# Sixteen tile slots, a reordered seam and a closing sum by neighbouring rows in an attention-plus-experts kernel

## The chip, the cores and the metric

The kernel runs on one core of a Trainium2 chip. The metric is the time of the program on the device in microseconds (us), as the median of several runs. The engines are named as in the profile: PE (TensorE matmul; PEld its weight loads), DVE (VectorE), ACT (ScalarE), POOL (GpSimd) and SP (SyncE, which here issues most plain DMAs). An engine's name with a "q" behind it is its instruction queue.

## What is computed

Sixteen sequences of 128 tokens with 256 features pass through one transformer layer. The first half is an adapted projection (a weight with a low-rank adapter chosen per sequence) and causal attention with 16 heads, added to the input. The second half multiplies each sequence by a matrix chosen per sequence, routes each token to 4 of 16 experts, and adds the weighted expert results:

```python
x = x + attn(cond(x, W, A, Bm, scalings, itok_B_0_6), Wq, bq, Wk, bk, Wv, bv, Wo, bo)
h = einsum('bsi,bio->bso', x, W2[itok_B_0_15]) + b2[itok_B_0_15][:, None, :]
logits = h @ router_weight.T + router_bias
top_val, top_idx = top_k(logits, 4);  scores = softmax(top_val) scattered to 16 experts
gate, up = split(einsum('th,ehd->etd', h, gate_up_proj) + gate_up_bias)   # clipped at 7
y = einsum('etd,edh->eth', (up + 1) * gate * sigmoid(1.702 * gate), down_proj) + down_bias
x = x + (y * scores.T[:, :, None]).sum(0)
```

## The kernel before, in words

**Three phases.** An attention loop over 16 batches (one sequence each); a seam, in which the last batches end and the expert tiles begin; and a tile loop over NT = 79 tiles of 128 gathered rows, each for one expert. A closing sum adds two accumulators.

**The attention loop.** Each engine has its own `step(i, par, half)`, which interleaves scores and softmax of batch i, the projections of batch i+1 and the tail (output projection, second matrix, routing) of batch i-1. On PE `p_h` (L569) makes the adapted projection of batch i+1 into PSUM bank `M[1]`, waiting for `x1_done` and `v_done`; ACT copies it to `hT` (`evac`), and `p_qk` (L583) reads that. On DVE `logits` and `choose` (routing) stand ahead of `v_out`. POOL scatters each batch's rows to the DRAM tensor `x_sorted`, by expert (`scatter`, four indirect DMAs a batch), two batches later.

**The plan.** In DVE's step 14 the counts of the first 12 batches become a plan of the first 32 tiles (expert, block of rows): `tiles_of`, `running_count`, `experts_past`, `pick_expert`, `skipped`, `early_tile`, `in_range`, `left_of_early`. Two small matmuls put it on one row (PE's step 15, L710), and SP, PE and DVE load registers from it. The other 47 tiles are planned later, between tiles (`RANK_AT`, `COUNTS_AT`, `ROW_AT`: the tiles at which the last batch's ranks, the counts and the row of the plan come).

**The seam.** PE and DVE run a hand-written order of batch 15's tail and tiles 0 to 4, then `tstep(t)`. In PE's `tstep`: `xt(t+1)` transposes the rows of the next tile (L636), `down(t-3)` is the second expert product (L685), `ht(t-2)` a transposition (L654), `gate_up(t)` the first expert product (L643). On DVE: `gub`, `gclip`, `uclip`, `y_out(t-2)`, `glu`.

**Slots and queues.** A tile's rows lie in one of RING = 8 slots `xg` in SBUF. SP's `load(k)` fetches the eight tiles of group k; the load into a slot waits until the tile that was there has been added. POOL's `add(t)` adds tile t's rows to `out` (even t) or to `more_rows` (odd t) with an accumulating indirect DMA, each after the one two before it has landed. In POOL's order the scatter of batch 14 stands ahead of the first add; that of batch 15 stands between adds 9 to 12. SP's order after the loop is `load(1)`, eight stores of padding rows, `load(2)`, eight more, `load(3)`, then the wait for the second plan, and the rest.

**The closing sum.** When all adds have landed, SP loads `out` and `more_rows` in four stages of 512 rows (row b*128+p of a stage to partition p, so that a partition receives four separate rows of 1 KB), DVE adds each stage, and SP stores it to `out`.

Of the kernel before, what the change touches and what calls it, by code (L numbers as in the profile page):

```python
# [18 lines left out]
G = 4  # L19
# [18 lines left out]
RING = 8  # L38
# [5 lines left out]
STATIC = 2 * RING  # L44
PADROWS = 128
ACCS = 2
STAGES = 4
SB = B // STAGES


def adaln_attn_moe(nc: bass.Bass, a, out):

    ctx = ExitStack()
    with ctx:
# [122 lines left out]
        xg = [kMf[:, i * XW:(i + 1) * XW] for i in range(RING - 1)] + [WkT[:].rearrange("p c n -> p (c n)")[:, 0:XW]]  # L177
# [6 lines left out]
        stage = [We[:, i * 2 * SB * H:(i + 1) * 2 * SB * H].rearrange("p (a b h) -> p a b h", a=2, b=SB) for i in range(STAGES)]  # L184
# [5 lines left out]
        M = bank[6:8]  # L190
        GU = bank[0:2]
# [66 lines left out]
        def planned(engine, row, k, back, n, top):  # L258

            _, v = nc.values_load_multi_w_load_instructions(  # L260
                plan[0:1, bass.ds(k * RING + (row * PLAN_COLS + PLAN_AT - back), n)], engines=(engine,), min_val=0, max_val=top,
                skip_runtime_bounds_check_because="the plan keeps its numbers in this range")
            return v

        def experts_of(engine, k):

            v = planned(engine, 0, k, PLAN_AT, PLAN_AT + RING, E - 1)
            return lambda u: v[PLAN_AT + u]

        def tile_steps(eng, engine, first, full, hi, body):  # L270


            def eight(k):
                expert = experts_of(engine, k)
                for u in range(RING):
                    if not isinstance(k, int) or RING * k + u < hi:
                        body(k * RING + u, u, k, lambda back, u=u: expert(u - back))
            with eng.Fori(0, full - first) as j:
                eight(j + first)
            for k in range(full, (hi + RING - 1) // RING):  # L280
                eight(k)
# [9 lines left out]
        def _(sp):  # L291
# [55 lines left out]
            def load(k):  # L347
                v = planned(mybir.EngineType.SP, 1, k, 0, RING, TCOLS - 1)
                for u in range(RING):
                    if not isinstance(k, int) or RING * k + u < NT:  # L350
                        wait(sp, s_added[u % 2], k * (RING // 2 * 16) + (u // 2 - 3) * 16)
                        sp.dma_start(xg[u], x_tiles[bass.ds(v[u], 1)].rearrange("o p w -> (o p) w")).then_inc(s_loaded[u], 16)

            def pad_behind(lo, hi):

                _, v = nc.values_load_multi_w_load_instructions(
                    first_pad[0:1, lo:hi], engines=(mybir.EngineType.SP,), min_val=0, max_val=TCOLS * 128 - 128,
                    skip_runtime_bounds_check_because="a count is at most the rows kept for an expert less 128")
                for i in range(hi - lo):
                    sp.dma_start(x_sorted[bass.ds(v[i], 128)], a["pad_tile"]).then_inc(s_pads, 16)  # L360
# [4 lines left out]
            def step(i, par, half):  # L365
# [5 lines left out]
                if isinstance(i, int) and i == B - 1:  # L371
# [5 lines left out]
                    load(0)  # L377
# [23 lines left out]
            with sp.Fori(0, NT // RING - EARLY // RING) as j:  # L401
                load(j + EARLY // RING)
            load(NT // RING)

            by_stage = [r[0:ROWS].rearrange("(n b p) h -> n p b h", b=SB, p=128) for r in (out, more_rows)]
# [5 lines left out]
            for n in range(STAGES):  # L411
                sp.wait_ge(s_sum_done, n + 1)
# [1032 lines left out]
```

## Time and profile before

| what | us |
|---|---|
| runs of the kernel, median (range) | 555.56 (553.95 to 560.13) |
| the profiled execution, its own time | 555.19 |
| span of the trace in that execution (first to last instruction) | 553.3 |
| PE busy | 497.8 (90%) |
| DVE busy | 413.8 (75%) |
| ACT busy | 250.1 (45%) |
| POOL busy | 260.4 (47%) |

The span is 1.9 us less than the execution's own time. In the trace the attention loop reaches its last step at about 248 us, the first expert product starts at 263.9, the last one of PE's instructions ends at 527.0, and the closing sum fills the rest. The chain that ended last, which the profile follows back from the last instruction, reaches back into the seam, to 284 us.

### The profile page before, as it was taken

The page shows a single profiled execution, that of the slowest core. Times are in us where ns is not written, and L with a number is a line of the kernel's source. Part 1 is how long each engine was busy: PE and PEld are TensorE (multiplying, and loading weights), DVE is VectorE, ACT ScalarE, POOL GpSimd, SP SyncE. Part 2 cuts the span into 40 slices and gives each one's busy share as a digit, 9 for nine tenths or more (in the row PEclk, how much of TensorE's full clock was granted, in tenths as well). Part 3 has the DMA queues.
Part 4 walks back from the last instruction along what each step waited for, and adds up shares of the span by engine and source line. Part 5 has one row for each costly group of instructions (what it writes and reads, how often), then busy time and mean ns, then how long its engine had stood idle before and what let it go on. Part 6 is the DMA issues. An engine that isn't in the chain of part 4 may idle for free. (4 is left out here: it accounts for less than half of the span.)

```text
span 553.3 us, 11299 instructions
## 1 busy us (share of the span) xinstructions
PE 497.8 (90%) x2676; PEld 328.0 (59%) x2677; DVE 413.8 (75%) x1132; ACT 250.1 (45%) x820; POOL 260.4 (47%) x196
## 2 busy tenths in 40 slices
PE   8899999999999999997889889899999999999900
PEld 4566777777666677764555546566566666656500
DVE  3578777778788877788686848588888878788812
ACT  1466666676666666666433313233333333333200
POOL 0233665555555666642164735345555554555520
PEclk9899999999999999998999979899999999999965
DMA  6934645554566663239135646555556555554469
GB/s 205 365 132 162 189 155 169 177 178 170 182 197 202 202 193 115 84 111 338 44 70 97 146 101 114 120 92 85 88 88 96 82 96 85 92 96 82 58 162 322
DMA packets 54973, 79.42 MB, mean 144 GB/s; under 512 B 6402, under 2 KB 43666, under 8 KB 54674
## 3 DMA queue, kind: packets, MB, share of 16 engines
q1 hardware_dynamic: 40498, 59.80, 35.1%
q0 software_dynamic: 14448, 19.31, 20.0%
q8 instruction: 11, 0.18, 0.1%
q14 instruction: 16, 0.13, 0.1%
HBM read 49.29 MB, written 28.23 MB: 140 GB/s over the span
## 5 line engine op out<-in xcount | busy, mean ns | idle before, releaser
L643 PE MATMUL bank<-We,xT 128*128 x316 | 150.6, 599 | 0.0
L840 ACT ACTIVATE P<-P,nmax 128x128 f32<-128x128 f32 x256 | 92.1, 394 | 47.7 <-DVE nmax L971 41.4
L435 POOL TENSOR_TENSOR kM<-kT,small 128x1024 f32<-128x1024 f32 x32 | 60.0, 1896 | 113.5 <-ACT kT L853 100.3
L685 PE MATMUL bank<-We,PT 128*128 x316 | 83.8, 389 | 2.9 <-ACT PT L877 2.6
L440 POOL DMA_INDIRECT x_sorted<-x,slot_row x64 | 63.1, 985 | 39.4 <-DVE x L1096 22.5
L643 PEld LDWEIGHTS bank<-We,xT 128*128 128x128 f32 x316 | 54.7, 193 | 38.1 <-issue 38.0
L867 ACT ACTIVATE xT<-bank 128x256 f32<-128x256 f32 x79 | 30.3, 383 | 94.9 <-PE bank L636 94.8
L601 PE MATMUL bank<-kM,qT 128*128 128x512 f32 x128 | 66.0, 621 | 0.2 <-issue 0.2
L685 PEld LDWEIGHTS bank<-We,PT 128*128 128x128 f32 x316 | 55.1, 194 | 9.8 <-issue 5.4
L847 ACT ACTIVATE PT<-bank 128x512 f32<-128x512 f32 x64 | 37.9, 592 | 29.5 <-PE bank L608 28.7
L467 POOL DMA_INDIRECT out_rows<-WqT,kM x20 | 31.8, 1592 | 34.2 <-DVE WqT L1118 30.4
L467 POOL DMA_INDIRECT out_rows<-WoT,kM x20 | 31.9, 1597 | 32.9 <-DVE WoT L1118 28.2
L636 PEld LDWEIGHTS bank<-small,kM 128*128 128x128 f32 x140 | 19.6, 144 | 44.3 <-issue 32.1
L971 DVE TENSOR_REDUCE nmax<-P 128x4 f32<-128x512 f32 x64 | 43.7, 684 | 1.7
L467 POOL DMA_INDIRECT more_rows<-WqT,kM x20 | 31.4, 1572 | 27.6 <-DVE WqT L1118 24.3
L966 DVE TENSOR_TENSOR P<-bank,patterns 128x512 f32<-128x512 f32 x64 | 43.4, 678 | 1.3 <-PE bank L601 1.2
L1102 DVE TENSOR_TENSOR WT<-bank,be 128x512 f32<-128x512 f32 x40 | 27.6, 690 | 19.8 <-PE bank L643 18.5
L618 PE MATMUL bank<-PT,vpad 128*32 128x128 f32 x512 | 40.4, 279 | 0.2 <-ACT PT L847 0.2
L608 PE MATMUL bank<-small,P 128*128 128x128 f32 x256 | 39.5, 277 | 0.4 <-ACT P L840 0.4
L636 PE MATMUL bank<-small,kM 128*128 128x128 f32 x140 | 27.5, 278 | 9.0 <-DMA kM<-x_sorted 9.0
L1102 DVE TENSOR_TENSOR WvT<-bank,be 128x512 f32<-128x512 f32 x39 | 26.9, 689 | 10.8 <-PE bank L643 10.8
L872 ACT ACTIVATE PT<-WT 128x256 f32<-128x256 f32 x40 | 16.6, 416 | 38.5 <-DVE WT L1107 38.5
(149 smaller groups left out, 861.4 us busy)
## 6 DMA issues: line engine op xcount, KB each, us to landing
We<-in_experts SPq DMA_DIRECT2D x16, 768.0 KB, 5.6
kM<-x_sorted SPq DMA_DIRECT2D x70, 136.5 KB, 2.6
be<-in_expert_biases SPq DMA_DIRECT2D x16, 384.0 KB, 6.9
W<-in_W SPq DMA_DIRECT2D x16, 256.0 KB
x_sorted<-in_pad_tile SPq DMA_DIRECT2D x17, 136.5 KB, 5.8
more_rows<-xb SPq DMA_DIRECT2D x1, 2176.0 KB, 10.6
xT<-in_xT SPq DMA_DIRECT2D x16, 128.0 KB
xrow<-in_x SPq DMA_DIRECT2D x16, 128.0 KB
```

What stands on the lines that cost most here:

```text
L435: pool.tensor_tensor(out=kM[:, c], in0=kT[:, c, :].unsqueeze(1).broadcast_to([128, CH, S]), in1=kmask[:].unsqueeze(2).broadcast_to([128, C ...
L440: pool.indirect_dma_start(out=x_sorted, out_offset=bass.IndirectOffsetOnAxis(ap=slot_row[bp][:, j:j + 1], axis=0), in_=x2[bp][:], in_offse ...
L467: pool.indirect_dma_start(out=(out, more_rows)[t % ACCS], out_offset=bass.IndirectOffsetOnAxis(ap=xg[t % RING][:, H:H + 1].bitcast(I32), a ...
L601: pe.matmul(SC[g][:], qT[:, c, :], kM[:, c, n:n + GH, :].rearrange("p e t -> p (e t)"), start=True, stop=True).then_inc(z["scores_ready"], 1)
L618: m = pe.matmul(PB[g % 2][at_row:at_row + 2 * HD, 0:S], v, PT[g % 2][:, n, :], start=(n % 2 == 0), stop=(n % 2 == 1))
L636: m = pe.transpose(XTB[par][:, c * 128:(c + 1) * 128], xg[slot][:, c * 128:(c + 1) * 128], ident[:])
L643: return pe.matmul(GU[par][:], xgT[par][:, c * 128:(c + 1) * 128], We[:, bass.ds(e * WE + c * 2 * D, 2 * D)], start=(c == 0), stop=(c == C ...
L685: m = pe.matmul(YB[par][:, 0:H], hhT[par][:, c * 128:(c + 1) * 128], We[:, bass.ds(e * WE + (C * 2 * D + c * H), H)], start=(c == 0), stop ...
L840: m = act.activation(P[:, g, n, :], P[:, g, n, :], ACT.Exp, bias=nmax[:, g, n:n + 1], accum_out=summed)
L966: dve.tensor_tensor(out=P[:, g], in0=SC[g][:].rearrange("q (h t) -> q h t", h=GH), in1=causal.rearrange("q (h t) -> q h t", h=GH), op=ALU. ...
L971: dve.tensor_reduce(out=nmax[:, g], in_=P[:, g], axis=AX.X, op=ALU.max, negate=True).then_inc(z["max_done"], 1)
L1102: dve.tensor_tensor(out=g2, in0=GU[par][:], in1=be[:, bass.ds(e * BE, 2 * D)], op=ALU.add)\
```

## The change

It has five parts.

1. **Loop.** `p_h` writes to bank 1 (`HB`), waiting only for the second group's mask; the waits for `x1_done` and `v_done` move to the first `p_qk`. DVE runs `v_out` ahead of `logits` and `choose`, whose second half is now `choose_mask`.
2. **Plan of the early tiles.** `early_tile` and `in_range` move from DVE's step 14 to step 15, `left_of_early` to tile 8; PE's small matmuls move behind `t_wo`, its register load ahead of `t_x2T`.
3. **Seam.** PE, ACT and DVE get another order: `t_wo` between the halves of `gate_up(1)`, `ht(0)` and `ht(1)` later, `x1_out` earlier. `place_slots`, `place_gates` of batch 14 and `choose` of batch 15 go behind tiles 4 to 7, the scatter of batch 14 between adds 4 to 7; later planning steps move by up to six tiles.
4. **Slots.** RING = 16: eight more slots in `P` and `W2[1]`. `load(1)` waits for the end of their use in attention instead of for adds; each later load waits for the tile 16 before. All padding stores stand among the loads of group 3.
5. **Closing sum.** Each partition takes 16 neighbouring rows. Five stages of 4, 4, 4, 2 and 2 of them; SP loads `out`, ACT loads `more_rows` (as soon as the odd adds have landed) and stores the sums.

```diff
-RING = 8
+RING = 16
+GROUP = 8
-STATIC = 2 * RING
+STATIC = 3 * GROUP
-STAGES = 4
-SB = B // STAGES
+OWN = ROWS // 128
+STAGE_ROWS = (4, 4, 4, 2, 2)
...
-        xg = [kMf[:, i * XW:(i + 1) * XW] for i in range(RING - 1)] + [WkT[:].rearrange("p c n -> p (c n)")[:, 0:XW]]
+        xg = [kMf[:, i * XW:(i + 1) * XW] for i in range(GROUP - 1)] + [flat(WkT)[:, 0:XW]]
+        xg += [Pf[:, i * XW:(i + 1) * XW] for i in range(GROUP - 1)] + [flat(W2[1])[:, 0:XW]]
...
+            return r[0:ROWS].rearrange("(p b) h -> p (b h)", b=OWN)[:, STAGE_FIRST[n] * H:(STAGE_FIRST[n] + STAGE_ROWS[n]) * H]
...
+            def load_one(turn, slot, block):
+                wait(sp, s_added[slot % 2], turn * (RING // 2 * 16) + (slot // 2 - (RING // 2 - 1)) * 16)
+                sp.dma_start(xg[slot], x_tiles[bass.ds(block, 1)].rearrange("o p w -> (o p) w")).then_inc(s_loaded[slot], 16)
...
+                for u in range(GROUP):
+                    load_one(turn, half * GROUP + u, v[u])
+                    for e in (2 * u, 2 * u + 1):
+                        sp.dma_start(x_sorted[bass.ds(behind[e], 128)], a["pad_tile"]).then_inc(s_pads, 16)
...
-            load(1)
-            sp.wait_ge(s_tinit, 16)
-            sp.wait_ge(s_first_pad, 1)
-            pad_behind(0, E // 2)
-            load(2)
-            pad_behind(E // 2, E)
-            load(3)
+            sp.wait_ge(z["pt_ready"], B * G)
+            sp.wait_ge(z["sum_done"], B * 2)
+            sp.wait_ge(z["x2_ready"], B)
+            load(1, 1, 0)
+            load(2, 0, 1)
+            load_and_pad(3, 1, 1)
...
             sp.wait_ge(s_added[0], 16 * ((NT + 1) // 2))
-            sp.wait_ge(s_added[1], 16 * (NT // 2))
             for n in range(STAGES):
-                for w in range(ACCS):
-                    sp.dma_start(stage[n][:, w], by_stage[w][n]).then_inc(s_sum_in[n], 16)
...
+                sp.dma_start(stage[n][0], stage_rows(out, n)).then_inc(s_sum_in[n], 16)
...
-            for t in range(SCATTER_AT):
+            for t in range(SCATTER_AT[0]):
                 add(t)
+            scatter_between(B - 2, SCATTER_AT[0])
+            for t in range(SCATTER_AT[0] + TOPK, SCATTER_AT[1]):
+                add(t)
+            scatter_between(B - 1, SCATTER_AT[1])
...
-                wait(pe, z["x1_done"], b - 1)
-                wait(pe, z["v_done"], b)
+                wait(pe, z["mask_done"], (b - 1) * G + 2)
...
-                        m = pe.matmul(M[1][:, k * S:(k + 1) * S], Wb[par][:, c, k * 128:(k + 1) * 128],
+                        m = pe.matmul(HB[:, k * S:(k + 1) * S], Wb[par][:, c, k * 128:(k + 1) * 128],
...
                     wait(pe, z["h_done"], i + 2)
+                    wait(pe, z["x1_done"], i)
+                    wait(pe, z["v_done"], i + 1)
                     p_qk(i + 1, WkT, "k_ready")
...
-            gate_up(1, 1, e(1))
+            gate_up_half(1, 1, e(1), 0)
             t_wo(B - 1)
+            gate_up_half(1, 1, e(1), 1).then_inc(f["gu_ready"], 1)
             xt(3, 1, 3, 0)
-            pe.wait_ge(z["evac_done"], B * G)
-            ht(0, 0)
             t_x1T(B - 1, 1)
             gate_up(2, 0, e(2))
             t_w2(B - 1, 1, B // 2 - 1)
             xt(4, 0, 4, 0)
-            ht(1, 1)
+            pe.wait_ge(z["evac_done"], B * G)
+            ht(0, 0)
...
+            act.wait_ge(s_added[1], 16 * (NT // 2))
+            for n in range(STAGES):
+                act.dma_start(stage[n][1], stage_rows(more_rows, n)).then_inc(s_sum_in[n], 16)
+            for n in range(STAGES):
+                act.wait_ge(s_sum_done, n + 1)
+                act.dma_start(stage_rows(out, n), stage[n][0]).then_inc(s_sum_out, 16)
...
+                if t == 4:
+                    place_slots(B - 2, 0)
+                if t == 5:
+                    place_gates(B - 2, 0)
+                if t == 6:
+                    choose(B - 1)
+                if t == 7:
+                    choose_mask(B - 1)
+                if t == 8:
+                    left_of_early()
...
-RANK_AT = 3
-COUNTS_AT = 5
-ROW_AT = 12
-GATES_AT = 6
-SCATTER_AT = 9
+RANK_AT = 7
+COUNTS_AT = 10
+ROW_AT = 18
+GATES_AT = 8
+SCATTER_AT = (4, 11)
```

## Rows read from the trace of the kernel before

**Rows 1.** Chain that ended last, 255 to 352 us: start, us, what.

```profile
284.23 3.81 DMA out_rows<-WqT,kM
288.20 2.36 DMA kM<-x_sorted
```

**Rows 2.** Timeline of PE, 238 to 356 us: start, us, instruction, [idle before <- releaser].

```profile
250.70 0.17 PE L537 MATMUL bank<-sel,patterns 128*128 128x16 bf16 x1 [1.84 <-DVE vpad L1037]
...
261.04 0.41 PE L636 MATMUL bank<-small,kM 128*128 128x128 f32 x2
...
263.94 1.88 PE L643 MATMUL bank<-We,xT 128*128 x4
...
271.44 0.41 PE L654 MATMUL bank<-small,W 128*128 128x128 f32 x2 [1.62 <-DVE W L1129]
...
280.01 1.88 PE L643 MATMUL bank<-We,xT 128*128 x4
...
290.60 0.44 PE L636 MATMUL bank<-small,kM 128*128 128x128 f32 x2 [2.54 <-DMA kM<-x_sorted]
...
298.32 1.88 PE L643 MATMUL bank<-We,xT 128*128 x4
...
302.10 1.88 PE L643 MATMUL bank<-We,xT 128*128 x4
...
320.90 0.69 PE L636 MATMUL bank<-small,kM 128*128 128x128 f32 x2 [3.98 <-DMA kM<-x_sorted]
...
351.14 0.69 PE L636 MATMUL bank<-small,kM 128*128 128x128 f32 x2 [2.46 <-DMA kM<-x_sorted]
```

**Rows 3.** Timeline of PE behind the last of these waits, 350 to 363 us.

```profile
357.09 1.88 PE L643 MATMUL bank<-We,xT 128*128 x4
...
360.11 1.88 PE L643 MATMUL bank<-We,xT 128*128 x4
```

**Rows 4.** Windows: length, busy us of PE, PEld, DVE, ACT, POOL, PEclk, DMA share, GB/s.

```profile
320.90:323.92 3.02, 3.02 (x11) 2.06 (x12) 0.00 (x0) 0.38 (x1) 0.00 (x0) 0.50 0.65 171
...
355.80:526.90 171.10, 169.57 (x675) 104.89 (x673) 142.24 (x337) 59.72 (x167) 89.83 (x58) 1.00 0.53 85
```

**Rows 5.** PE's waits in the loop, 25 to 248 us: us in total, times, longest.

```profile
PE bank L576 <- DVE x L1010: 5.0, 9, 0.9
```

**Rows 6.** Timeline in one step of the loop: the weights of the first `p_qk`.

```profile
208.36 0.97 PEld L583 LDWEIGHTS bank<-hT,WkT 128*128 128x128 f32 x8 [0.25 <-ACT hT L831]
```

**Rows 7.** SP's last expert biases (three DMAs, the last issued at 246.86): landing times.

```profile
DMA to landing us min/median/max: 8.7/10.9/13.7
```

**Rows 8.** SP's load of tile 0, issued at 255.2: landing time.

```profile
DMA to landing us min/median/max: 5.7/5.7/5.7
```

**Rows 9.** Timeline of DVE: slots and gates of one batch, then one choice.

```profile
258.12 0.22 DVE L1076 TENSOR_TENSOR prod<-onehot,rank 128x64 f32<-128x64 f32 x1
...
259.45 0.24 DVE L1096 TENSOR_SCALAR x<-gate,einv 128x16 f32<-128x16 f32 x1
...
281.31 0.17 DVE L1048 MAX8 top<-lg 128x8 f32<-128x16 f32 x1
...
282.37 0.27 DVE L1062 TENSOR_REDUCE sel<-onehot 128x16 bf16<-128x64 f32 x1
```

**Rows 10.** Timeline of ACT: the first of two table loads around batch 15's gates.

```profile
288.08 1.28 ACT L862 ACT_TABLE_LOAD   x1
```

**Rows 11.** Timeline of SP: the first eight padding stores.

```profile
310.49 5.68 SPq L360 DMA_DIRECT2D x_sorted<-in_pad_tile  x8
```

**Rows 12.** Timeline of POOL: the last two adds, tiles 77 and 78.

```profile
526.53 1.55 POOL L467 DMA_INDIRECT more_rows<-WqT,kM  x1 [0.44 <-issue]
...
528.79 1.55 POOL L467 DMA_INDIRECT out_rows<-WoT,kM  x1 [0.71 <-issue]
```

**Rows 13.** Windows: expert loads (rows of 3 and 6 KB), then the closing sum's loads.

```profile
254.00:255.00 1.00, 1.00 (x4) 0.84 (x3) 1.00 (x3) 0.64 (x3) 0.00 (x0) 0.50 1.06 421
...
541.00:542.00 1.00, 0.00 (x0) 0.00 (x0) 0.32 (x1) 0.00 (x0) 0.00 (x0) 0.50 1.10 349
```

More of the change, by code:

```diff
@@ L43 @@
 PLAN_STEP = EARLY_B + 2
-STATIC = 2 * RING
+STATIC = 3 * GROUP
 PADROWS = 128
 ACCS = 2
-STAGES = 4
-SB = B // STAGES
+OWN = ROWS // 128
+STAGE_ROWS = (4, 4, 4, 2, 2)
+STAGES = len(STAGE_ROWS)
+STAGE_FIRST = tuple(sum(STAGE_ROWS[:n]) for n in range(STAGES))
 def adaln_attn_moe(nc: bass.Bass, a, out):
@@ L183, in adaln_attn_moe @@
         yb = halves(WqT) + halves(WoT)
-        stage = [We[:, i * 2 * SB * H:(i + 1) * 2 * SB * H].rearrange("p (a b h) -> p a b h", a=2, b=SB) for i in range(STAGES)]
+        stage = [[We[:, (w * OWN + first) * H:(w * OWN + first + n) * H] for w in range(ACCS)]
+                 for first, n in zip(STAGE_FIRST, STAGE_ROWS)]
         bank = [ps(f"bank{i}") for i in range(8)]
@@ L190, in adaln_attn_moe @@
         M = bank[6:8]
+        HB = bank[1]
         GU = bank[0:2]
@@ L260, in planned @@
             _, v = nc.values_load_multi_w_load_instructions(
-                plan[0:1, bass.ds(k * RING + (row * PLAN_COLS + PLAN_AT - back), n)], engines=(engine,), min_val=0, max_val=top,
+                plan[0:1, bass.ds(k * GROUP + (row * PLAN_COLS + PLAN_AT - back), n)], engines=(engine,), min_val=0, max_val=top,
                 skip_runtime_bounds_check_because="the plan keeps its numbers in this range")
@@ L265, in experts_of, with eight, stage_rows @@
         def experts_of(engine, k):
-            v = planned(engine, 0, k, PLAN_AT, PLAN_AT + RING, E - 1)
+            v = planned(engine, 0, k, PLAN_AT, PLAN_AT + GROUP, E - 1)
             return lambda u: v[PLAN_AT + u]
         def tile_steps(eng, engine, first, full, hi, body):
-            def eight(k):
+            def eight(k, half, turn):
                 expert = experts_of(engine, k)
[L275 to L281, printed above, removed]
+                for u in range(GROUP):
+                    if not isinstance(k, int) or GROUP * k + u < hi:
+                        body(k * GROUP + u, half * GROUP + u, turn, lambda back, u=u: expert(u - back))
+            with eng.Fori(0, (full - first) // 2) as j:
+                for n in range(first, first + 2):
+                    eight(j * 2 + n, n % 2, j + n // 2)
+            for k in range(full, (hi + GROUP - 1) // GROUP):
+                eight(k, k % 2, k // 2)
+        def stage_rows(r, n):
+            return r[0:ROWS].rearrange("(p b) h -> p (b h)", b=OWN)[:, STAGE_FIRST[n] * H:(STAGE_FIRST[n] + STAGE_ROWS[n]) * H]
         def within(t, off, n=B):
@@ L455, in step @@
                     scatter(i - 2, par)
-            steps(pool, -1, B + 1, 3, B - 1, step)
+            steps(pool, -1, B, 3, B - 1, step)
+            residual(B - 1, (B - 1) % 2, B // 2 - 1)
             for par in range(2):
```

177 lines of the change are left out of this document (90 added, 87 removed).

## The prediction

> **What bounds the kernel now.** I read the chain that ended last first, then the timelines of the engines that it names, then windows. The chain is plain over the last third: two expert products of PE per tile, over and over, until the closing sum. From one tile's first product to the next it takes 360.11 - 357.09 = 3.02 us [rows 3], and PE works 169.57 of 171.10 us of that stage at a granted clock of 1.00, while DVE works 142.24 [rows 4]: 142.24 / (171.10 / 3.02) = 2.51 us a tile, so DVE has half a microsecond a tile to spare. PE is the bound there, and nothing in the change makes a tile cheaper for it.
>
> Ahead of that stage the chain leaves PE. It passes from an add's landing (284.23 + 3.81) to SP's load into the slot that the add has freed (288.20, landed 2.36 later) to PE's transposition at 290.60 [rows 1]. In PE's timeline the same wait shows three times, at tiles 8, 16 and 24: 2.54, 3.98 and 2.46 us idle for a load [rows 2]. Each is the first tile of a turn of the eight slots. After the second, PE's granted clock is 0.50 (1.2 of 2.4 GHz) [rows 4].
>
> How much the seam loses as a whole: the first product of tile 4 starts at 280.01 [rows 2], that of tile 24 at 357.09 [rows 3]. These are 77.1 us for 20 tiles; at 3.02 they would be 60.4, and the ranks, counts and plan row that PE also makes there are some 0.4 (an estimate from their short matmuls). So 16.3 us are lost: 9.0 in the three waits, the rest in the slow clock behind them and in tiles that wait for DVE, such as 302.10 - 298.32 = 3.78 instead of 3.02 [rows 2].
>
> **Part by part.** *Sixteen slots* (parts 4 and 3 of the change). Tile 8's load no longer waits for an add but for batch 15's use of `P` and `W2[1]`, which ends with its second matrix product, about 9 us behind the start of `gate_up(0)` by the order of PE's work; the tile is wanted after some 26 (14 to tile 4, and four tiles). Tile 16 waits for add 0, tile 24 for add 8, each eight tiles (24 us) ahead of its use. What is moved into SP's queue: sixteen padding stores now stand between the loads of tiles 24 to 31. Eight of them took 5.68 us of the queue [rows 11], so sixteen and eight loads are about 15. That group can begin when add 8 has landed, near tile 12 or 13, and end near tile 20, paced by adds 8 to 15; tile 31 is wanted eleven tiles later. The second plan comes six tiles later, at tile 20 instead of 14, and tile 32 is wanted at 31: still 33 us. On POOL the scatter of batch 14 no longer holds back add 0 but stands between adds 4 to 7, as batch 15's did between later adds. So I take all load waits, and the clock they cost, as gone: 16.3 less what DVE still costs.
>
> *DVE's inserted work.* The late planning steps stay in the tiles. New there are the slots and gates of batch 14 (258.12 to 259.69, 1.6 us) and the spread choice of batch 15 (281.31 to 282.64, 1.3) [rows 9], formerly partly under PE's other work, and `left_of_early`, about 0.4 like the steps of its kind. That is 3.3 us in tiles 4 to 8, where five tiles leave 5 x 0.5 = 2.5: 0.8 uncovered. The two crowded tiles of before lose 0.8 each [rows 2], and I leave them so. Loss 2.4. ACT's two table loads (1.28 each [rows 10]) lay beside the wait for tile 8, and this cover is gone; but ACT works only 59.72 of 171.10 us in the tile stage [rows 4], 1.05 of 3.02 a tile, so that 3 us come mostly out of its idle time; nothing counted. Bounds of DVE's cost: nothing (then 2.4 more gain) and 0.8 in each of the nine tiles with the heavier steps or a wait for PE, 7.2. Gain of the stage: 16.3 - 2.4 = **13.9**.
>
> *The hand-written order.* From the first product of tile 0 to that of tile 4 are 280.01 - 263.94 = 16.07 us [rows 2]. The idle 1.62 ahead of the first `ht` goes, because `t_x1T`, `gate_up(2)`, `t_w2` and a transposition now stand ahead of it, 3.0 us of PE's own work. Some 0.6 of smaller idle time is left, of which I give back 0.4. Gain **2.0**, between 1.3 and 2.4.
>
> *The plan of the early tiles.* PE waits 1.84 us for a late `v_out` at 250.70 [rows 2]; without four plan steps ahead of it, that goes. But PE then meets the next thing that is late: tile 0. The last expert biases, issued at 246.86, land up to 13.7 us later, at 260.6 [rows 7], and tile 0's load, behind them in the same queue, at 255.2 + 5.7 = 260.9 [rows 8]; PE transposes tile 0 at 261.04 [rows 2]. The transfers ahead of it are not moved, so I let tile 0 come at 260.75. That is 0.3 earlier. What also becomes shorter is the way from there to `gate_up(0)`, 263.94 - 261.04 = 2.9, of which some 1.9 are matmuls: PE's register load, most of the rest, now stands ahead of `t_x2T`. Gain **1.3**, between 0.3 and 3.3 (if the transfers come earlier).
>
> *The loop.* PE waits 5.0 us in nine steps for `x1_out` ahead of `p_h` [rows 5], and this wait goes. I count nothing: the next product, `p_qk`, starts when ACT has made `hT` [rows 6], and ACT makes it behind exponentials that the change doesn't touch. The idle time moves two instructions on. Bounds: 0 and 5.0.
>
> *The closing sum.* Half of it can start when add 77 has landed instead of add 78: 528.79 - 526.53 = 2.26 us [rows 12]; I take 2.1, as the two queues meet later. The loads, twice 2.1 MB, run at 349 GB/s with rows of 1 KB, expert loads with rows of 3 and 6 KB at 421 [rows 13]: 12.0 us against 10.0. New pieces have 2 and 4 KB; between 0 and 2.0 I take 0.9. The smaller last stage saves DVE's and the store's last few tenths, which I leave out. Gain **3.0**, between 2.1 and 4.5.
>
> The Trainium skill speaks against this part. Its page "DMA: Bandwidth & Descriptors", section "Issuing engines are not separate DMA queues", says that a second issuing engine saves only issue time; my sum asks no more of it than the earlier start. Its section "Specifications" gives about 358 GB/s as the limit of one core's HBM traffic; by it the loads would be 11.7 us, an estimate, and the gain 2.4. The expert loads went past that figure [rows 13], so I keep mine.
>
> **Sum.** 13.9 + 2.0 + 1.3 + 3.0 = 20.2. The profiled execution took 555.19 us (span 553.3 and 1.9 around it), so 535.0. It lies 0.4 below the median of the runs, within their spread, and I add nothing for that.
>
> **Rivals.**
> - *DVE becomes the bound of the seam.* With the loads early, the nine heavy tiles lose 0.8 each, 7.2 instead of 2.4: 539.8. For it speaks 302.10 - 298.32 [rows 2]; against it DVE's spare time [rows 4]. 13%.
> - *The loads of the sum are no faster with longer rows* (the skill's limit, above, would do this): only the 2.1 of the earlier start: 535.9. 15%.
> - *The loop's wait really goes.* If `hT` follows `p_h` rather than ACT's exponentials, 5.0 more: 530.0. Against it stands the releaser of the weight load [rows 6]. 12%.
> - *The slots don't run ahead*: SP, in order, is held by the padding's wait or the plan, and tiles 16 and 24 still come late. Only 2.0 + 1.3 + 3.0 are left: 548.9. 5%.
> - *Slower.* `p_h` shares bank 1 with the scores of the second head group and waits for their mask; `p_qk` behind it now waits for three things. If that delays `hT`, every one of some 14 steps pays. From 20.2 / 14 = 1.4 us a step on, the kernel is no faster; at 2 us it would be 563. Against it: DVE makes that mask two steps ahead of the `x1_out` for which `p_h` waits today. 3%.
>
> **How the numbers follow.** The forecast itself has 52%, with its own range 530.5 to 538.5 from the bounds above. The predicted time is its 535.0. Range: 529.5 to 541.0, which holds it and the first three rivals and leaves out the last two. About 1% (5.6 us) is what a measurement of this kernel can tell from no change. Faster by more than that: all cases but the last and a part of the fourth, 0.95; within 1%: 0.03; slower: 0.02.
>
> **What would show it.** Right: no idle time of PE for `kM<-x_sorted` (or the new slots) behind tile 0; granted clock 1.00 from tile 0 to the end; 62 to 64 us from tile 4's first product to tile 24's; 14 from tile 0's to tile 4's; the loop's steps as long as now; 21.5 us from the last add's issue to the end. Wrong: tiles of 3.8 us with DVE as releaser (first rival), steps shorter by 0.3 or more (third), an idle PE at tile 16 or 24 (fourth), `hT` later in the step (fifth). The forecast also falls if PE, which must now wait some 2 us for tile 0, comes out of that wait at half its clock, as it did at tile 16: that would cost about 1.6.

## The result

| | before | after |
|---|---|---|
| runs of the kernel, median (range), us | 556.11 (553.95 to 560.13) | 536.66 (535.0 to 539.86) |
| ratio of the two, 95% interval | | 0.965 (0.958 to 0.972) |
| the profiled execution, its own time, us | 555.19 | 537.75 |
| its span, us | 553.3 | 535.9 |
| PE busy in it, us | 497.8 | 491.2 |
| DVE busy in it, us | 413.8 | 411.0 |

The kernel is 3.5% faster: 535.0 us were forecast, 536.66 measured, within the range. The total hides that the largest term had the right size although the reason given for it turned out not to be needed, and that another, forecast at 1.3 us, came out at -0.4 in the profiled execution. The account is made with the spans, 553.3 - 535.9 = 17.4 us; the profiled execution lies 1.1 us above the median of its kernel.

### The profile page after: what moved, and what is told of

It reads as the page before. It is cut to its first block, busy times and chain, and to the rows that moved or that the text cites. A ratio compares the mean times of both kernels' runs of the same rounds, so it can differ in the third digit from the quotient of the medians.

```text
span 535.9 us, 11275 instructions
## 1 busy us (share of the span) xinstructions
PE 491.2 (92%) x2676; PEld 326.5 (61%) x2677; DVE 411.0 (77%) x1133; ACT 251.9 (47%) x820; POOL 260.7 (49%) x196
## 4 chain that ended last, share of the span: by engine, by line
PE 65%; DVE 16%; issue 6%; DMA 5%; ACT 5%; DVEq 1%; POOL 0%; SPq 0%; ACTq 0%; POOLq 0%
PE bank L662 21%; PE bank L704 10%; PE bank L602 6%; PE bank L620 5%; ACT P L858 4%; PE bank L637 4%; PE bank L627 3%; PE bank L655 3%; PE bank L673 3%; PE bank L535 2%; DVE nmax L997 2%; DVE P L992 2%; DVE rsum L1005 2%; PE bank L609 2%; DMA We<-out_rows 1%
## 5 line engine op out<-in xcount | busy, mean ns | idle before, releaser
L662 PE MATMUL bank<-We,xT 128*128 x316 | 149.7, 595 | 0.0
L704 PE MATMUL bank<-We,PT 128*128 x316 | 82.3, 383 | 2.0 <-ACT PT L895 1.8
L662 PEld LDWEIGHTS bank<-We,xT 128*128 128x128 f32 x316 | 54.2, 192 | 37.2 <-issue 37.2
L620 PE MATMUL bank<-kM,qT 128*128 128x512 f32 x128 | 64.1, 605 | 0.0
L704 PEld LDWEIGHTS bank<-We,PT 128*128 128x128 f32 x316 | 54.0, 190 | 8.8 <-issue 4.5
L637 PE MATMUL bank<-PT,vpad 128*32 128x128 f32 x512 | 41.2, 283 | 6.0 <-ACT PT L865 6.0
L637 PEld LDWEIGHTS bank<-PT,vpad 128*32 128x32 f32 x512 | 23.6, 110 | 24.9 <-ACT PT L865 21.5
L627 PEld LDWEIGHTS bank<-small,P 128*128 128x128 f32 x256 | 30.0, 143 | 6.7 <-issue 3.6
L1023 DVE COPY oT<-bank 64x128 f32<-64x128 f32 x64 | 18.2, 285 | 20.6 <-PE bank L637 20.0
L482 POOL DMA_INDIRECT out_rows<-WqT,kM x10 | 16.2, 1620 | 29.7 <-DVE WqT L1148 27.2
L895 ACT ACTIVATE PT<-bank 128x256 f32<-128x256 f32 x79 | 29.0, 367 | 3.0 <-PE bank L673 3.0
```

The costliest lines, as they stand in the source:

```text
L620: pe.matmul(SC[g][:], qT[:, c, :], kM[:, c, n:n + GH, :].rearrange("p e t -> p (e t)"), start=True, stop=True).then_inc(z["scores_ready"], 1)
L627: m = pe.transpose(PB[g % 2][:, n * S:(n + 1) * S], P[:, g, n, :], ident[:])
L637: m = pe.matmul(PB[g % 2][at_row:at_row + 2 * HD, 0:S], v, PT[g % 2][:, n, :], start=(n % 2 == 0), stop=(n % 2 == 1))
L662: return pe.matmul(GU[par][:], xgT[par][:, c * 128:(c + 1) * 128], We[:, bass.ds(e * WE + c * 2 * D, 2 * D)], start=(c == 0), stop=(c == C ...
L704: m = pe.matmul(YB[par][:, 0:H], hhT[par][:, c * 128:(c + 1) * 128], We[:, bass.ds(e * WE + (C * 2 * D + c * H), H)], start=(c == 0), stop ...
```

## The profile after

First the row of busy times and the row of clocks on the page, then PE's timeline through the seam. A timeline row gives start, duration, engine, line, operation, tiles, shapes, and in brackets the idle time before it with what ended it.

```profile
PE 491.2 (92%) x2676; PEld 326.5 (61%) x2677; DVE 411.0 (77%) x1133; ACT 251.9 (47%) x820; POOL 260.7 (49%) x196
PEclk9899999999999999999799999999999999999975
```

```profile
248.13 0.17 PE L557 MATMUL bank<-sel,patterns 128*128 128x16 bf16 x1
252.02 0.29 PE L735 MATMUL bank<-small,tile_of 128*1 128x36 f32 x4 [0.83 <-DVE tile_of L1203]
260.71 0.66 PE L655 MATMUL bank<-small,kM 128*128 128x128 f32 x2 [3.25 <-DMA kM<-x_sorted]
264.30 2.56 PE L662 MATMUL bank<-We,xT 128*128 x4
279.14 1.02 PE L662 MATMUL bank<-We,xT 128*128 x2
294.25 1.88 PE L662 MATMUL bank<-We,xT 128*128 x4
296.92 0.18 PE L680 MATMUL bank<-sel,patterns 128*128 128x16 bf16 x1 [0.57 <-ACT PT L895]
298.21 1.88 PE L662 MATMUL bank<-We,xT 128*128 x4
342.51 1.88 PE L662 MATMUL bank<-We,xT 128*128 x4
```

L557 is the rank matmul that stood at 250.70 with a wait of 1.84 [rows 2]; that wait is gone. The L662 rows are the first products of tiles 0, 4, 9, 10 and 24. No wait for a tile's rows is left behind tile 0, and the only long idle time is the one for tile 0 itself, 3.25 us. Behind it the clock is low, as the windows show (columns: stretch, its length, busy time and instructions of PE, PEld, DVE, ACT, POOL, granted clock, DMA share, GB/s):

```profile
258.00:260.70 2.70, 0.00 (x0) 0.02 (x1) 0.55 (x2) 0.09 (x1) 2.09 (x3) 0.66 1.02 332
260.70:264.30 3.60, 3.59 (x20) 3.12 (x21) 1.48 (x9) 0.56 (x2) 1.56 (x2) 0.50 0.73 268
264.30:267.00 2.70, 2.70 (x9) 1.07 (x10) 0.00 (x0) 2.27 (x5) 0.00 (x0) 0.75 0.00 2
```

PE is busy without a break from 260.70 to 264.30, but at 0.50, the lower of its two levels (1.2 GHz), after it had stood idle.

The account by stretches, first product to first product:

| stretch | before, us | after, us | gain | forecast |
|---|---|---|---|---|
| start of tile 0 (absolute) | 263.94 | 264.30 | -0.4 | 1.3 |
| tile 0 to tile 4 | 16.07 | 14.84 | 1.2 | 2.0 |
| tile 4 to tile 24 | 77.08 | 63.37 | 13.7 | 13.9 |
| tile 24 to the issue of the last add | 171.7 | 172.0 | -0.3 | 0 |
| issue of the last add to the end | 24.5 | 21.4 | 3.2 | 3.0 |
| sum | | | 17.4 | 20.2 |

The closing sum, in a timeline of POOL and the queues (SPq and ACTq are the issuing sides of SP and ACT), and the last rows of the chain:

```profile
514.54 1.55 POOL L482 DMA_INDIRECT out_rows<-WoT,P  x1 [0.95 <-DMA out_rows<-WqT,P]
515.82 2.82 ACTq L969 DMA_DIRECT2D We<-more_rows  x5
520.50 2.42 SPq L428 DMA_DIRECT2D We<-out_rows  x5
526.65 5.04 DVE L1402 TENSOR_TENSOR We<-We 128x1024 f32<-128x1024 f32 x5 [13.40 <-DMA We<-out_rows]
```

```profile
514.54 5.94 DMA out_rows<-WoT,P
521.38 7.86 DMA We<-out_rows
529.26 1.83 DVE We L1402 x2
```

ACT's loads of `more_rows` begin 4.7 us ahead of SP's loads of `out`. But the last add now lands 5.94 us after its issue. The last add of the kernel before took 3.80, as its chain shows:

```profile
528.79 3.80 DMA out_rows<-WoT,kM
```

## Experiments

All start from the changed kernel unless another is named. "Twenty tiles" is the time from tile 4's first product to tile 24's: 77.08 us before, 63.37 after.

### Were the sixteen slots the cause of the seam's gain?

The prediction gave the slots the credit. With sixteen addresses kept, this kernel lets each load wait for the tile eight before, as in the kernel before.

```diff
-                wait(sp, s_added[slot % 2], turn * (RING // 2 * 16) + (slot // 2 - (RING // 2 - 1)) * 16)
+                wait(sp, s_added[slot % 2], turn * (RING // 2 * 16) + (slot // 2 - (GROUP // 2 - 1)) * 16)
```

> The changed kernel, but each tile's load waits for the tile eight before it to be added, as with eight slots, though there are sixteen. Theory (the slots carry the gain of the seam): the three load waits come back at tiles 8, 16 and 24 with half the clock behind some of them; from the first product of tile 4 to that of tile 24 some 75 us instead of 63.4, and a time near 548. Rival (the order of the planning work and of the scatters carries it, the slots only follow): 63 to 66 us there, time near 537.

Measured: 537.47 us (535.59 to 538.84), ratio 0.966 (0.961 to 0.971). Twenty tiles: 276.84 to 340.34, 63.5 us. The theory of the slots fell: with the rest of the change in place, the waits stay away without them. What else could it be? Two queue orders: the scatter of batch 14 (POOL) no longer ahead of the first add, and the padding stores (SP) no longer ahead of the loads of tiles 16 and 24. Four kernels separate them. First both orders put back, with eight-tile waits:

```diff
+            sp.wait_ge(s_tinit, 16)
+            sp.wait_ge(s_first_pad, 1)
+            pad_behind(0, E // 2)
             load(2, 0, 1)
-            load_and_pad(3, 1, 1)
+            pad_behind(E // 2, E)
+            load(3, 1, 1)
...
-            steps(pool, -1, B, 3, B - 1, step)
-            residual(B - 1, (B - 1) % 2, B // 2 - 1)
+            steps(pool, -1, B + 1, 3, B - 1, step)
...
-            scatter_between(B - 2, SCATTER_AT[0])
...
             glu(2, 0, 2, e(2))
+            place_slots(B - 2, 0)
+            place_gates(B - 2, 0)
             logits(B - 1)
```

> The changed kernel with slot waits of eight tiles, and with both queue orders of the kernel before: the scatter of batch 14 (and DVE's slots and gates for it) ahead of the first add, and eight padding stores ahead of the loads of tiles 16 and 24 each. The slots' addresses stay sixteen. Theory A (the orders of the two queues made the three waits): PE waits again for tiles 8, 16 and 24, some 1, 3 and 2 us, part of it at half the clock behind, and tile 4 to tile 24 takes 69 to 76 us instead of 63.4. Theory B (something else in the spread of the seam removed them): no wait of more than 0.5 us there and 63 to 64.5 us.

Measured: 553.59 us (549.34 to 555.23), ratio 0.996 (0.992 to 1.000); twenty tiles 278.14 to 355.47, 77.33 us, a little beyond the range of theory A. Almost the whole gain of the kernel is gone, and PE's timeline shows the three waits again:

```profile
288.41 0.44 PE L650 MATMUL bank<-small,P 128*128 128x128 f32 x2 [2.34 <-DMA P<-x_sorted]
320.85 0.69 PE L650 MATMUL bank<-small,kM 128*128 128x128 f32 x2 [7.16 <-DMA kM<-x_sorted]
351.06 0.44 PE L650 MATMUL bank<-small,P 128*128 128x128 f32 x2 [2.73 <-DMA P<-x_sorted]
```

They stand where those of [rows 2] stood (2.54, 3.98, 2.46), the middle one longer. POOL's timeline shows the first cause: four scatters, some 1.3 us apart, stand from 276.57 on ahead of the first add, which is issued at 281.74; in the kernel with eight-tile waits alone it came at 277.27.

```profile
276.57 1.05 POOL L453 DMA_INDIRECT x_sorted<-x,slot_row  x1 [15.24 <-DVE x L1119]
281.74 1.63 POOL L480 DMA_INDIRECT out_rows<-WqT,kM  x1 [0.30 <-issue]
```

Then each order alone, with eight-tile waits (the two halves of the diff above), and both orders with sixteen-tile waits.

> Slot waits of eight tiles and only the padding stores as before (eight of them ahead of the loads of tile 16 and of tile 24); the scatter of batch 14 stays between adds 4 to 7. Theory P (the padding makes the waits for tiles 16 and 24): no wait for tile 8; tile 16's load queues behind eight stores (some 5.7 us), and PE waits 1 to 4 us for it and 1 to 3 us for tile 24; tile 4 to tile 24 takes 66 to 72 us. Theory S (the scatter ahead of the first add, which delays every add, is what makes all three late; with early adds the padding has room): no wait above 0.5 us and 63 to 64.5 us.

> Slot waits of eight tiles and only the scatter of batch 14 as before (with DVE's slots and gates for it, ahead of the first add); the padding stays among the loads of group 3. Theory S (the scatter delays the first adds): PE waits some 2.5 us for tile 8, then the loads stay late by the adds behind it: 1 to 3 us more at tiles 16 or 24, and tile 4 to tile 24 takes 67 to 72 us. Theory P (the padding is the main cause): a wait of at most 2.5 us for tile 8 and none at tiles 16 and 24: 64 to 66.5 us.

> Both queue orders as before (scatter of batch 14 ahead of the first add, eight padding stores ahead of the loads of tiles 16 and 24 each), but slot waits of sixteen tiles. Against the run with eight-tile waits and these orders (77.3 us from tile 4 to tile 24, waits of 2.3, 7.2 and 2.7 us) the number of slots alone is changed. Theory 1 (sixteen slots would have been enough by themselves, as the prediction had it): no wait above 0.5 us for a load behind tile 0, 62.5 to 64.5 us, and 535 to 538 us in all. Theory 2 (SP works in order, so its queue stays late behind the padding whatever the slots): waits of 1 us or more at tile 16 or 24 remain, 66 to 75 us.

| slot waits | scatter of 14 ahead of add 0 | padding ahead of tiles 16, 24 | PE's wait at tile 8 / 16 / 24, us | twenty tiles, us | median, us |
|---|---|---|---|---|---|
| 16 (the change) | no | no | none | 63.4 | 536.7 |
| 8 | no | no | none | 63.5 | 537.5 |
| 8 | yes | no | 2.3 / 0 / 0 | 65.2 | 541.5 |
| 8 | no | yes | 0 / 7.1 / 2.6 | 75.3 | 547.6 |
| 8 | yes | yes | 2.3 / 7.2 / 2.7 | 77.3 | 553.6 |
| 16 | yes | yes | 0 / 7.0 / 0 | 71.6 | 547.9 |

The medians of the third, fourth and sixth row are of two runs each. The padding alone costs 11.8 us (75.3 - 63.5; theory P had the places right, but gave 72 us at most for the twenty tiles). The scatter alone costs 1.7, as theory P said, and 1.8 more, outside the twenty tiles, at tile 32, where this kernel's PE waits 1.76 us for its load, which SP issues behind the last padding. With both orders back, sixteen slots remove the waits at tiles 8 and 24, 5.7 us, but not the one at tile 16: the second theory of the last run held. What holds tile 16 is told by SP's waits from 255 to 335 us in that run (columns: queue and line, what it waited for, us in total, times, longest):

```profile
SPq L409 <- DVE BT L1216: 29.8, 1, 29.8
SPq L361 <- DMA more_rows<-WqT,P: 3.6, 1, 3.6
```

L409 is the wait for `first_pad`, the place of the padding, which DVE knows at 307.55 only: the counts moved from tile 5 to tile 10. SP stands there for 29.8 us with tile 16's load behind it, then issues eight stores (308.49, 5.69 us), and only at 314.95 the load; PE gets it at 319.80, 4.85 us later, while an undisturbed load took 2.36 [rows 1]. In the kernel before, the place of the padding was known at 295.10:

```profile
295.10 0.16 DVE L1189 TENSOR_TENSOR BT<-bank,small 1x16 int32<-1x16 f32 x1 [1.30 <-PE bank L685]
```

SP reached the padding only at 310.49 there [rows 11], held by its eight slots. In the two kernels with eight-tile waits and the padding at its old place it is much the same: the slots hold SP until 305 or 306, and it waits 2.4 us more for the counts. So the 7.0 us of the last run are the price of the later counts, which the kernel before did not have. Two things are shown: with both queue orders changed, the eight extra slots are not needed; with the padding at its old place and the counts late, they are not enough. Whether sixteen slots alone, with the counts at tile 5, would have freed the kernel before was not run. For tile 16 an estimate from these rows speaks for it: 295.1, eight stores of 5.7 and a load of 4.9 behind them end near 306, and PE asked for the tile at 316.9 (320.90 - 3.98).

### The wait for tile 0

The prediction named a wait of 2 us for tile 0, and the half clock behind it, as what would make it wrong. Both came in the profiled execution, with 3.25 us. If they come from the transfers of the last experts, which stand ahead of tile 0's rows, then issuing them earlier removes both.

```diff
                 if within(i, -1):
                     store(i - 1, 1 - par, half if par else half - 1)
-                if within(i, 1):
-                    late(i + 1, 1 - par, half + 1 if par else half)
                 if isinstance(i, int) and i == B - 2:
                     sp.wait_ge(z["h_ready"], B)
                     for e in range(E - HELD, E):
                         expert(e)
+                if within(i, 1):
+                    late(i + 1, 1 - par, half + 1 if par else half)
```

> The changed kernel, but SP issues the last three experts ahead of batch 15's row, matrix and bias loads (both stood in the same step, the experts behind). Theory (tile 0 is late because its load queues behind the expert transfers): the experts go out about 6 us earlier, tile 0 lands before PE asks for it at 257.4, the wait of 3.25 us and the half clock behind it go, the first product of tile 0 starts at about 259.5 instead of 264.3, and the time falls by 4 to 5, to about 532. Rival (tile 0 is late by its own issue and latency): its landing stays near 260 and the time near 536.7.

Measured: 532.85 us (531.54 to 534.25), ratio 0.956 (0.951 to 0.961). PE's timeline:

```profile
249.72 0.17 PE L557 MATMUL bank<-sel,patterns 128*128 128x16 bf16 x1
258.90 0.38 PE L655 MATMUL bank<-small,kM 128*128 128x128 f32 x2
261.02 1.88 PE L662 MATMUL bank<-We,xT 128*128 x4
```

No wait, the pair of transpositions takes 0.38 instead of 0.66, and from the rank matmul to tile 0's first product it is 11.3 us instead of 16.2. Tile 0 to tile 4 takes 14.16 us, as forecast (14.07). Two later kernels with this edit show no wait for tile 0 either, and 14.16 us again. The cause is shown.

What the wait costs differs from one execution to the next. Five other profiles have the program of the changed kernel up to tile 4: those of the kernels with eight-tile waits and with the padding alone put back, and of three described below (the closing sum's halves starting together, its short pieces, no table loads). PE waits 1.97 to 2.46 us for tile 0 in them. In two, with waits of 1.97 and 2.31, the granted clock stayed at 1.00, and from tile 0's transposition to its product it took 1.97 and 1.96 us; in the other three, and in the changed kernel's profile, the clock fell and it took 2.3 to 3.6. The one without table loads, as PE's row and the window behind it:

```profile
260.18 0.41 PE L655 MATMUL bank<-small,kM 128*128 128x128 f32 x2 [2.31 <-DMA kM<-x_sorted]
```

```profile
260.20:262.14 1.94, 1.94 (x20) 1.72 (x21) 0.82 (x6) 0.40 (x2) 1.62 (x3) 1.00 1.04 376
```

Counted from the first rank matmul of each trace (at 49.20 us before, at 48.90 in the changed kernel's), tile 0's first product comes 0.5 to 2.3 us earlier than before in these five, and 0.7 later in the changed kernel's profile.

### The loop's wait

PE's waits in the loop, 80 to 245 us, after (the first lines of the view):

```profile
PE bank L637 <- ACT PT L865: 4.9, 11, 0.5
PE bank L602 <- ACT hT L849: 2.4, 11, 0.2
```

The wait for `x1_out` [rows 5] is gone, and the time stands at `p_qk` (L602, for `hT`), as the prediction said it would, and at L637 (the product of the attention weights with the values), which it did not name: a step is 15.3 us in both kernels. The reason given was ACT's order, `hT` behind exponentials. Then `hT` ahead of two of them must pay:

```diff
-                    exps(i, 2, last=GH // 2)
                 if proj:
                     evac(two(hT), (M[1] if isinstance(i, int) and i == -1 else HB)[:, 0:C * S], "h_ready", "h_done", i + 1, "v_ready", i + 1)
...
+                if attn:
+                    exps(i, 2, last=GH // 2)
```

> The changed kernel, but ACT copies hT ahead of the first two exponentials of the third head group instead of behind them. Theory (the loop's step is set by the way from ACT's exponentials over hT to p_qk, which is why the earlier p_h brought nothing): p_qk starts 0.3 us earlier in each step, a step takes 15.0 instead of 15.3 us and the time falls by 3 to 5. Rival (DVE's queue sets the step and hT has room): steps stay at 15.3, time within 1 us of 536.7.

Measured: 533.65 us (531.74 to 534.36), ratio 0.958 (0.953 to 0.963). Ten steps, rank matmul to rank matmul, take 150.27 us (94.05 to 244.32) instead of 153.05 (95.08 to 248.13), 0.28 a step. The wait at L602 is gone from the view and the one at L637 has stayed:

```profile
PE bank L637 <- ACT PT L865: 5.0, 11, 0.5
```

So the loop's wait did move on to ACT's exponentials, and the change by itself gained nothing there.

### The closing sum

ACT waits for the even adds too, so that the two halves start together:

```diff
+            act.wait_ge(s_added[0], 16 * ((NT + 1) // 2))
```

> The changed kernel, but ACT loads more_rows only when the even adds have landed too, so that both halves of the closing sum start together, as before. Theory of the prediction (the earlier start is worth 2.1): from the last add's issue to the end 23.5 us instead of 21.4. Rival (the early loads take from the last add, which now lands 5.9 us after its issue instead of 3.8, what they win): the last add lands after 3.8 us again, and 21.4 to 22 us to the end.

Measured: 539.66 us (538.09 to 541.76), ratio 0.970 (0.964 to 0.976). From the last add's issue (513.43) to the end (536.9) 23.5 us, against 21.4. The early start is worth 2.1, the prediction's figure. The add landed 3.61 us after its issue here, 2.3 earlier than beside ACT's loads; from its landing to the end it is 19.9 us against 15.4. So the early start gains 4.4 and gives 2.3 back, because the loads delay the add that everything waits for. Then the pieces, of the loads and of the stores, with two queues and five stages kept:

```diff
-            return r[0:ROWS].rearrange("(p b) h -> p (b h)", b=OWN)[:, STAGE_FIRST[n] * H:(STAGE_FIRST[n] + STAGE_ROWS[n]) * H]
+            return r[0:ROWS].rearrange("(b p) h -> p b h", b=OWN)[:, STAGE_FIRST[n]:STAGE_FIRST[n] + STAGE_ROWS[n], :]
```

> The closing sum keeps its two queues and five stages, but each partition takes rows 128 apart, as before, so that the pieces of a transfer are 1 KB instead of 4 and 2 KB. Theory of the prediction (longer pieces move faster): the loads run at about 350 GB/s as before (windows of 1 us, mid-stage) instead of 375 to 414, and the time from the last add's issue to the end grows from 21.4 by 1.0 to 2.0 us, to 22.4 to 23.4. Rival (the rate is that of two queues and not of the pieces): 375 GB/s or more, and 21.0 to 21.8 us. Tiles and loop: as in the changed kernel.

Measured: from the last add's issue (511.98) to the end (534.4) 22.4 us, 1.1 more than with long pieces, at the lower end of the theory and outside the rival. (Here too the add landed earlier, in 4.09 us instead of 5.94: from its landing the short pieces cost 2.9.) Windows of 1 us, first the changed kernel, then this one:

```profile
520.00:521.00 1.00, 0.00 (x0) 0.00 (x0) 0.00 (x0) 0.00 (x0) 0.00 (x0) 0.50 1.00 410
521.00:522.00 1.00, 0.00 (x0) 0.00 (x0) 0.00 (x0) 0.00 (x0) 0.00 (x0) 0.50 1.06 406
524.00:525.00 1.00, 0.00 (x0) 0.00 (x0) 0.00 (x0) 0.00 (x0) 0.00 (x0) 0.50 0.96 342
```

```profile
522.00:523.00 1.00, 0.00 (x0) 0.00 (x0) 0.00 (x0) 0.00 (x0) 0.00 (x0) 0.50 1.10 347
523.00:524.00 1.00, 0.00 (x0) 0.00 (x0) 0.00 (x0) 0.00 (x0) 0.00 (x0) 0.50 1.09 349
524.00:525.00 1.00, 0.00 (x0) 0.00 (x0) 0.82 (x1) 0.00 (x0) 0.00 (x0) 0.50 1.09 348
```

The DMA share is full in both. In the eight windows from 519 to 527, pieces of 4 and 2 KB move 382 GB/s on average (342 to 410, the lowest and the two highest shown), pieces of 1 KB 351 (345 to 370). The whole run, 536.83 us (median of two runs), can't tell 1 us.

### What makes tile 10 late

The largest loss left in the tiles is from tile 9's first product to tile 10's: 294.25 to 298.21, 3.96 us instead of 3.02. ACT loads two tables just before, which the prediction had costed at nothing. One kernel takes them away:

```diff
-                act.activation(etop[:], dtop[:], ACT.Exp).then_inc(z["etop_done"], 1)
+                act.activation(etop[:], dtop[:], ACT.Sigmoid if isinstance(b, int) and b == B - 1 else ACT.Exp).then_inc(z["etop_done"], 1)
```

> The gates of the last batch use a sigmoid in place of the exponential, so that ACT loads no table between tiles 8 and 10 (the output of the last batch changes by it). Everything else is the changed kernel. Theory: ACT's two table loads, 1.28 us each, are what makes tile 9 to tile 10 take 3.96 us; without them 3.0 to 3.2 us, and tile 4 to tile 24 takes 62.4 to 62.7 instead of 63.4. Rival: the steps that DVE makes there (the plan's left-over step and the ranks of the last batch) cost the time: 3.6 to 4.0 us for that tile, with DVE in the place of ACT as what PE waits for, and 63.1 to 63.6 for the twenty tiles.

Measured: 4.09 us for that tile, twenty tiles 63.5 us, 536.52 us in all (median of two runs). The theory fell. In DVE's timeline of this run, the evacuation of tile 8 comes late, with no wait for another engine:

```profile
291.28 0.26 DVE L1090 TENSOR_REDUCE sel<-onehot 128x16 bf16<-128x64 f32 x1
292.38 0.69 DVE L1132 TENSOR_TENSOR WT<-bank,be 128x512 f32<-128x512 f32 x1 [0.83 <-issue]
```

At that place DVE reads the expert numbers of the next eight tiles (and of the four before them) from the plan into registers; it does so again at tile 16 (0.96 us in the changed kernel). The kernel before stands still at tile 8 as well:

```profile
298.95 0.69 DVE L1102 TENSOR_TENSOR WT<-bank,be 128x512 f32<-128x512 f32 x1 [0.85 <-issue]
```

The next kernel moves both reads four tiles ahead. It also carries the two edits that had paid, so these first by themselves:

> Both earlier edits together: SP issues the last three experts ahead of the last late loads (no wait for tile 0), and ACT copies hT ahead of the first two exponentials of group 2 (loop step 15.02 instead of 15.29 us). They touch different stretches, so if each gain is a gain of the path, they add: alone they gave 536.7 - 532.9 = 3.8 and 536.7 - 533.7 = 3.0 us, so about 529.9 us (528.5 to 531.5), ratio to the kernel before 0.953 (0.950 to 0.956). Rival: a loop that is 4 us shorter brings the experts' transfers no earlier, so that the wait for tile 0 comes back and eats the loop's gain: 532.5 to 533.5 us, with 2 us or more idle ahead of the transposition of tile 0 and a granted clock of 0.50 behind it.

Measured: 529.43 us (529.06 to 530.05), ratio 0.953 (0.947 to 0.959): 7.2 us below the changed kernel, against 6.8 for the sum of the two. They add; this version beats both kernels. Then the reads:

```diff
                 if t % GROUP == 0:
-                    e = experts_of(mybir.EngineType.DVE, t // GROUP)
+                    e = e_next
...
+                if t % GROUP == 4:
+                    e_next = experts_of(mybir.EngineType.DVE, t // GROUP + 1)
                 tstep(t, u, t // RING, lambda back, u=t % GROUP: e(u - back))
```

> On the kernel with both earlier edits (experts first, hT first; 529.4 us): DVE reads the expert numbers of tiles 8 to 15 and 16 to 23 from the plan four tiles earlier, at tiles 4 and 12, where it has idle time (0.74 us ahead of the evacuation of tile 4), instead of at tiles 8 and 16. In the changed kernel it stands still for 0.84 and 0.96 us at these reads, with no instruction and no wait in its row. Theory: this standstill is what is left of the slow tiles there, together with the spread choice; then tile 9 to tile 10 takes 3.1 to 3.5 us instead of 4.0, tile 16 to 18 loses its 0.4, and tile 4 to tile 24 takes 62.3 to 62.9 us instead of 63.5; about 528.6 us in all (527.8 to 529.2). Rival: the read waits for something else that is there only at tile 8 (or DVE pays the same at tile 4, where its idle time is not real): 63.3 to 63.6 us for the twenty tiles and 529 to 530 us in all.

Measured: 527.42 us (526.5 to 529.65), ratio 0.948 (0.944 to 0.952), but the twenty tiles take 63.6 us: the rival. Tile 9 to tile 10 is 3.82 us, against 4.06 without this edit; at tile 16 the 0.5 us between tiles 16 and 18 are gone; and the read at tile 12, where DVE makes the counts, now costs PE 0.93 us. DVE's timeline of this run at tiles 8 and 12:

```profile
283.03 0.69 DVE L1133 TENSOR_TENSOR WT<-bank,be 128x512 f32<-128x512 f32 x1
285.41 0.48 DVE L1155 SCALAR_TENSOR_TENSOR PT<-PT,P,WT 128x256 f32<-128x256 f32 x1 [0.72 <-ACT PT L890]
297.44 0.69 DVE L1133 TENSOR_TENSOR WT<-bank,be 128x512 f32<-128x512 f32 x1 [0.85 <-issue]
```

The standstill at tile 8 has left L1133, and DVE now waits 0.72 us for ACT, which is still at its tables:

```profile
281.67 1.28 ACT L880 ACT_TABLE_LOAD   x1
282.97 0.21 ACT L880 ACTIVATE etop<-dtop 128x4 f32<-128x4 f32 x1
283.19 1.28 ACT L965 ACT_TABLE_LOAD   x1
284.86 0.41 ACT L890 ACTIVATE PT<-WT 128x256 f32<-128x256 f32 x1
```

So two causes seem to stand side by side there, DVE's standstill and ACT's tables: with either one taken away, the tile is nearly as late (4.09 and 3.82) as with both. A kernel without both was not run, so this is not shown. The 2.0 us by which this run lies below the one before it are not from the twenty tiles, and the two intervals overlap. In the profiled executions 1.9 of 2.5 us lie ahead of the first rank matmul (47.10 against 49.02), where the two programs are the same; the granted clock of the first 32 us was 1.00 against 0.95. They are no gain of the edit as far as these profiles show.

## Why the prediction came out right, and where it didn't

- **What bounds the kernel.** Right: behind tile 24 nothing changed (171.7 and 172.0 us).
- **Sixteen slots, 13.9 us.** The size was right (13.7), the reason was not the one that carried it. The step that failed is "tile 16 waits for add 0, tile 24 for add 8" as the reason why the waits go. With eight-tile waits they go as well; in this kernel it was the two queue orders, which the prediction went through only to see that they do no harm. Its own rows pointed to them: eight stores of 5.68 us directly ahead of a late load [rows 11], and a late first add [rows 1]. That the size came out was luck in so far as either way leaves no wait. With the old orders and the late counts the number of slots brings 5.7 us; what it alone would have brought to the kernel before stays open.
- **DVE's inserted work, loss 2.4.** About right in size: 63.4 less the 60.4 of the prediction leaves 3.0, of which it had 0.4 for PE's own short matmuls. DVE's standstill at register reads (0.84 and 0.96 us) was named in no term; the one at tile 8 is inside the crowded tiles of the kernel before (0.85 us), which the prediction carried over. Leaving out ACT's tables had no effect on the time; when DVE was on time, though, DVE and then PE waited for ACT behind them.
- **The hand-written order, 2.0.** 1.2 was measured; 1.9 where the slow clock behind tile 0 is gone (14.16 us). The clock took the rest: in the changed kernel's profile the first product alone took 2.56 us instead of 1.88. Of the five other profiles with this order, the two with the clock at 1.00 take 14.2 and 14.6 us, the other three 15.1 to 15.5.
- **The plan of the early tiles, 1.3.** The mis-sized term: -0.4 in the profiled execution. The wait of 1.84 went, and came back, longer, as 3.25 us for tile 0. "The transfers ahead of it are not moved" was right and decided it; and the rows came as forecast (PE took them at 260.71, against 260.75); what failed in this execution is that the path from tile 0's rows to its product would be shorter by 1.0, 1.9 us instead of 2.9: it took 3.59, since PE ran at 0.50. The prediction had named this case, at 1.6; it was 1.7 in this stretch (1.3 + 0.4). In the two profiles in which the clock stayed at 1.00 the path took the 1.9 to 2.0 us forecast. So the working was right, and what it left out is that the clock falls in some executions and not in others; why was not tested.
- **The loop, 0.** Right, and for the reason given, as far as `hT` goes: made earlier, it shortens a step by 0.28 us. The wait at L637 was not foreseen.
- **The closing sum, 3.0.** Right: 3.2, of which 2.1 for the start and 1.1 for the pieces when each is undone alone. Not foreseen was that the last add lands 2.1 us later.

  The sentence of the Trainium skill that was set against this part (page "DMA: Bandwidth & Descriptors", section "Issuing engines are not separate DMA queues": a second issuing engine saves only issue time) holds as far as it goes; the 2.1 us come from one queue being allowed to start while the other must still wait. Its limit of about 358 GB/s ("Specifications") is not borne out by this kernel, which runs on one core: in the eight windows of 1 us from 519 to 527 the changed kernel moved 342 to 410 GB/s, in seven of them 367 or more.

In all 17.4 us instead of 20.2: 1.7 less at tile 0, 0.8 less in the order behind it, 0.3 less at the end of the tiles; the rest cancels. The rivals: no load rate as before (the pieces paid), no shorter loop, no late slots. DVE did become late at tile 10, but not in nine tiles.

## What to carry over

When a first tile waits for its load, read the queue that issues the load from the front: what stands ahead of it, and what that waits for. More buffers help only against a wait for a buffer; a load that stands in its queue behind something that waits for other work (here 29.8 us for the counts, then eight stores) stays late with any number of them. And a wait removed ahead of a fixed arrival (a landing, another engine's order) comes back behind it, here in some executions with a slow clock on top, so the arrival has to move with it. And one profile is one execution: where several profiles share a stretch of the program, compare them before a difference of 1 us is given a cause.

## What the runs showed of the hardware

- The last accumulating add of a tile landed in 3.6 us (both halves of the sum starting together) and 3.8 us (the kernel before) with no loads beside it, in 4.1 beside loads with pieces of 1 KB, and in 5.9 beside loads with pieces of 2 to 4 KB; one case each.
- DVE stood still for 0.83 to 1.08 us when it read twelve numbers into registers; the profiles show it as idle time for "issue", not as work. When the read moved to tile 12, the standstill (0.85 us) moved with it.
- A load of one tile, 2.4 us with no stores ahead of it [rows 1], took 4.8 behind eight stores of padding that had all been issued (issued at 314.95, PE's start at 319.80).
- PE's granted clock, behind waits for tile 0 between two phases: it stayed at 1.00 behind 1.97 and 2.31 us and fell behind 2.16, 2.37, 2.46 and 3.25, in six profiles with the same program up to there.
